# Row maxima of a causal attention kernel held in f16 and turned by an f16 product

## The edit

`mneg` becomes f16, a second identity in f16 is written once by GpSimd, and the turn is a plain f16 product with that identity in place of an f32 transpose. The semaphore `half_done` now counts the identity first and `minus_half` second. GpSimd makes the f16 identity before `const_done` reaches 2.

```diff
-        mneg = f32(cut(16), 2, 8)
+        mneg = f16(cut(8), 2, 8)
+        identh = f16(cut(P // 2), P)
@@ gpsimd
             g.tensor_copy(identb, identf).then_inc(const_done, 1)
+            g.tensor_copy(identh, identf).then_inc(half_done, 1)
@@
-            pool.wait_ge(half_done, 1)
+            pool.wait_ge(half_done, 2)
             inverse_root(0)
@@ tensor, prepare
                 if c == 2:
                     pe.wait_ge(cols_done, 2)
+                    pe.wait_ge(half_done, 1)
@@ tensor, step
                     pe.wait_ge(max_done, count(x, 8, 8))
-                    pe.transpose(sn_b[(5 * x[1] + 4) % 2][0:8, 0:P], mneg[:, x[1] % 2, :], identf).then_inc(mt_mm, 1)
+                    pe.matmul(sn_b[(5 * x[1] + 4) % 2][0:8, 0:P], mneg[:, x[1] % 2, :], identh, start=True, stop=True).then_inc(mt_mm, 1)
```

## The computation

```python
q = jnp.einsum('bpm,hmd->bphd', x, Q_w) + Q_b
k = jnp.einsum('bpm,hmd->bphd', x, K_w) + K_b
v = jnp.einsum('bpm,hmd->bphd', x, V_w) + V_b
logits = jnp.einsum('bqhd,bkhd->bhqk', q, k) / math.sqrt(D_HEAD)
logits = jnp.where(causal, NEG_MASK, logits)
scores = jax.nn.softmax(logits, axis=-1)      # the row maximum is subtracted here
attn = jnp.einsum('bhqk,bkhd->bqhd', scores, v)
```

## Baseline

| what | value |
|---|---|
| time, median of 3 runs | 389.1 us (387.0, 389.1, 390.27) |
| the profiled execution's own time | 389.23 us |
| its span in the trace | 387.4 us |
| TensorE (PE) busy | 359.9 us, 93% of the span |
| VectorE (DVE) busy | 333.0 us, 86% |
| ScalarE (ACT) busy | 310.2 us, 80% |
| GpSimd (POOL) busy | 247.2 us, 64% |
| DMA moved | 33.64 MB, mean 87 GB/s |
| GpSimd's copy of the f32 identity to bf16 (line 414) | starts at 2.71 us, 0.29 us |

### Profiler output for the unedited kernel

One profiled execution on the slowest core, in us unless ns is written; L12 is line 12 of the kernel. 1 busy time (PEld: TensorE's weight loads), 2 busy tenths in 40 slices (PEclk: granted clock), 3 DMA queues, 4 the chain that ended last, 5 costly groups with the idle time before them and its releaser, 6 DMA issues. The chain is left out here.

```text
span 387.4 us, 14465 instructions
## 1 busy us (share of the span) xinstructions
PE 359.9 (93%) x4926; PEld 269.6 (70%) x4926; DVE 333.0 (86%) x1241; ACT 310.2 (80%) x622; POOL 247.2 (64%) x222
## 2 busy tenths in 40 slices
PE   5466899999999999999999999999889999999994
PEld 2132477777778777777777877788779985566663
DVE  5857789999999999999999999999998669678567
ACT  2556899888899889988889988998993638878882
POOL 5005477677677766767767777677483227779893
PEclk9967899999999999999999999999999999999999
DMA  8997455434553345533454334553300000000010
GB/s 194 216 238 178 117 110 119 91 84 95 118 109 85 81 96 118 112 81 81 101 119 106 81 81 102 119 109 83 117 3 3 2 3 0 3 28 8 22 30 28
DMA packets 43634, 33.64 MB, mean 87 GB/s; under 512 B 10160, under 2 KB 43088, under 8 KB 43600
## 3 DMA queue, kind: packets, MB, share of 16 engines
q1 hardware_dynamic: 43600, 33.19, 39.2%
HBM read 5.85 MB, written 1.05 MB: 18 GB/s over the span
## 5 line engine op out<-in xcount | busy, mean ns | idle before, releaser
L444 POOL TENSOR_TENSOR arena<-arena 128x512 f16<-128x512 f32 x152 | 179.4, 1189 | 77.7 <-ACT arena L578 67.5
L1043 PE MATMUL bank<-arena 128*128 128x128 f16 (+3 forms) x528 | 118.8, 260 | 9.2 <-DVE arena L857 5.3
L841 DVE CUSTOM_DVE_ANT_0 arena<-bank,arena 128x128 bf16<-128x128 f32 (+3 forms) x256 | 117.4, 487 | 4.5 <-issue 4.2
L1044 PE MATMUL bank<-arena 128*128 128x128 f16 (+3 forms) x528 | 119.6, 259 | 0.0
L1045 PE MATMUL bank<-arena 128*128 128x128 f16 (+3 forms) x528 | 118.0, 259 | 0.0
L571 ACT ACTIVATE arena<-bank 128x512 f32<-128x512 f32 x160 | 95.3, 596 | 16.9 <-PE bank L1140 16.0
L578 ACT ACTIVATE arena<-arena 128x512 f16<-128x512 f32 x128 | 81.4, 636 | 0.0
L1136 PE MATMUL bank<-arena 128*128 128x128 f16 (+3 forms) x256 | 76.4, 301 | 0.6 <-ACT arena L571 0.6
L1043 PEld LDWEIGHTS bank<-arena 128*128 128x128 f16 x528 | 51.7, 98 | 24.3 <-DVE arena L857 7.7
L1153 PE MATMUL bank<-arena 128*128 128x128 f16 (+3 forms) x256 | 61.8, 304 | 6.1 <-DVE arena L841 3.9
L1167 PE MATMUL bank<-arena 128*128 128x65 f16 x640 | 64.5, 195 | 1.1 <-issue 1.1
(11 more groups left out here) (105 smaller groups left out, 655.9 us busy)
## 6 DMA issues: line engine op xcount, KB each, us to landing
arena<-arena SPq DMA_DIRECT2D x64, 192.0 KB, 2.8
arena<-arena SPq DMA_DIRECT2D x64, 128.0 KB, 2.4
arena<-arena SPq DMA_DIRECT2D x64, 64.0 KB, 2.4
arena<-in_L_attn_x_dram SPq DMA_DIRECT2D x4, 256.0 KB, 3.9
arena<-arena SPq DMA_DIRECT2D x4, 256.0 KB, 6.6
arena<-in_L_ffn_up_proj_dram SPq DMA_DIRECT2D x2, 512.0 KB, 4.5
out_dram<-arena SPq DMA_DIRECT2D x8, 128.0 KB, 1.9
arena<-in_L_attn_Q_w_dram SPq DMA_DIRECT2D x1, 512.0 KB, 5.2
```

Source lines behind the costliest of these rows:

```text
L444: g.tensor_tensor(Pl[:, n[1] % 2, u, :], P32[:, (5 * n[1] + u) % 4, :], Ph[:, n[1] % 2, u, :], ALU.subtract).then_inc(pl_done, 1)
L841: v.tensor_tensor_reduce(junk[:, idx % 2, first:first + n], sn_b[idx % 2][:, first:first + n], mask[:, S - n:S], -1.0 / SC, 3e38, ALU.add, ...
L1043: pe.matmul(dst, ah, bh, start=first, stop=False)
L1044: pe.matmul(dst, ah, bl, start=False, stop=False)
```

## Timing with the edit

The edit cost 0.79% of the run time.

The changed kernel takes 391.25 us (median; 390.4 to 393.5, 11 runs) against 388.76 us for the kernel before (387.0 to 390.3, 11 runs). The ratio is 1.0079, with a 95% interval of 1.0059 to 1.0099: slower, by about 3.1 us by the ratio and 2.5 us by the medians.

The account below looks back on a forecast made before the run. TensorE was taken to bound the kernel where the change acts. Shorter turns were to save 1.5 us, with nothing from VectorE or the identity copy: 389.1 - 1.5 = 387.6 us, range 385.3 to 389.8 us.

Parts of the forecast that it names:

- TensorE sets the step: Pipelined attention stage: TensorE, busy 49.79 of 50 us, bounds it; savings come off the step if VectorE is not slower.
- The time that the turn occupies on TensorE falls from 0.11 to 0.06 us: Each step's turn of the 128x8 row maxima: f32 slot 0.11 us, f16 slot 0.06 us, read from another f16 product.
- 1.6 us of gain: All 32 turns on TensorE: 32 x (0.11 - 0.06) = 1.6 us at most, some 1.4 to 1.6 us expected.
- VectorE's narrow result write: VectorE's 256 maxima: nothing expected; as strongest slower case, 0.05 us each, 12.8 us, some 4 us showing: 393 us.
- The copy of the identity and the wait: One 128x128 GpSimd copy in the first 7 us, off the path (bf16 twin 0.29 us); TensorE needs it at third step.

## Afterwards

### Why the prediction was wrong

**The main cause.** The turn's weight load, which the f32 transpose had run under the product ahead, starts only with the turn itself in the f16 form, and the full load behind it is held up likewise. TensorE, the engine that sets the step, loses 0.09 us ahead of each turn and some 0.10 us behind it and gets back 0.05 us of shorter streaming: 0.47 us from the product ahead of the turn to the one behind it instead of 0.33, which made 2.9 us in the 27 steps from the fourth to the 31st turn. With the f16 maxima, copy and wait all kept, but the turn widened to 72 columns, the kernel took 388.59 us (ratio 0.9993, 0.9968 to 1.0018, to the kernel before), and with 64 columns 392.7 us (1.0113, 1.0069 to 1.0156). The forms divide so: with 72 and 128 columns in f16 and with the f32 transpose of 8 columns the load is pulled ahead (0.22 us from the product ahead to the turn); with 64 columns in f16, 8 columns in f16 (plain or transpose) and 8 columns in a plain f32 product it is not (0.31 us). What makes this difference no run shows.

**TensorE sets the step: held for what was added.** It was busy 49.79 of 50 us before and 49.94 after, and three of four steps grew by just what the turn's surroundings grew, 0.14 to 0.15 us. The fourth, at a new pair of heads, had 0.2 us of waiting for VectorE in it, which took the loss up. For what is taken away it held in two of four steps only, as told below.

**The time that the turn occupies on TensorE falls from 0.11 to 0.06 us: the step that failed.** It rose: 0.15 us to the next product, and 0.09 us more ahead of the turn. The 0.06 us was taken from an f16 product of 128 moving columns whose stationary operand was 128 columns wide, among products as wide. Its load ran under the product ahead; the turn's does not. The streaming itself did become shorter (0.06 us to the next product once the turn was widened to 72 or 128 columns), but what the turn occupies is streaming plus what is lost where its load and the next are not pulled ahead. The time was read from a row with another shape of stationary operand, and that was the shape that mattered. The column of the trace that would have warned, 128*8 beside 128*128, stood in the rows read.

The turn's load uses all 128 rows in every form (128*8 to 128*128 in the rows), as do the products on either side of it, so the rows can't divide the forms; with 72 columns the load started 0.22 us ahead of its product, with 64 columns together with it. The time of the load itself does not divide them either: 113 ns with 72 columns and 98 ns with 128, both hidden, against 106 ns with 64 and 82 ns with 8 in f16, neither hidden.

**1.6 us of gain: oversized even where the load is hidden.** With the turn widened to 128 columns it occupied 0.06 us, as forecast, and from the fourth to the 31st turn the kernel took 215.18 us, against 215.87 before: 0.7 us less, not 27 x 0.05 = 1.4. Only two of the four steps shortened by 0.05 us (7.88 against 7.93); the others stayed at 8.31 and 8.00. At 8.31, the step with a new pair of heads, TensorE's waits for VectorE grew from 1.3 to 1.6 us in six steps; why the step of 8.00 stayed is open. In the time as a whole it did not show (0.9996, 0.9978 to 1.0014).

**VectorE's narrow result write: rightly set at nothing,** but named as the strongest way to the slower side, and the slower side came by the turn's load, which the prediction does not name. Reading a maximum out took 83 ns in f32 and 85 ns in f16, and the kernels of 72 and 128 columns have the f16 write and no loss.

**The copy of the identity and the wait: rightly nothing.** With f32 maxima and the f32 transpose put back and both of these kept, the kernel took 388.68 us (1.0006, 0.9985 to 1.0027).

### What to carry to other kernels

On a TensorE with no time to spare, look at where a product's weight load starts before pricing the product by its streaming: the turn was cheap here only as long as that load stayed under the product ahead (0.28 us around the turn, against 0.47 in the changed kernel). Don't take its slot from a product with another number of stationary columns. Where a small operand (8 columns here) sits among full-width products, try padding it: here 72 and 128 columns took back the whole 0.8% (0.9993 and 0.9996 of the kernel before) and 64 did not (1.0113), and the wider load cost nothing that could be measured.

### What the runs showed of the hardware

- Around products with 128 stationary columns, a turn of 8 columns in f16 (plain or transpose) or of 64 in f16 did not have its load pulled ahead, and neither did the full load behind it: 0.31 us to the turn and 0.15 to 0.18 us behind it. With 72 or 128 columns both loads ran ahead: 0.22 and 0.06 us. The plain f32 turn of 8 columns had 0.31 us too, and a narrow load did run under a narrow product there: of the two products that it became, the second load started some 0.01 us after the first, ahead of its own product.
- The f32 transpose of 8 columns had its load pulled ahead and occupied 0.11 us; the f16 transpose of the same 8 columns had not, and cost 0.15 us behind and 0.09 us ahead. The narrower type is the dearer here.
- A plain f32 product of 128 moving columns ran as two, the second 0.11 us after the first, and took 0.32 us to the next product; the f32 transpose took 0.11 us. If some 0.09 us of the 0.32 go to the load behind it, as with the f16 turn (0.15 against 0.06), it would be about 2 to 1 without that, an estimate from these rows.
